# A cross-attention and FFN block on one core: its steps laid out anew, preparation moved to the front

## The chip, the cores and the metric

The program runs on one core of a Trainium2 chip. Five engines work side by side on their own instruction streams and meet at semaphores: TensorE (PE, matmul), VectorE (DVE), ScalarE (ACT), GpSimd (POOL) and SyncE (SP), which here issues nearly all DMA. The metric is the device time of one execution in microseconds (us).

## The reference, cut to what matters

```python
x = x + xattn(layernorm(x), ctx, ctx, mask)      # 8 batches, 256 tokens, width 128, 16 heads of 8
x = x + ffn(layernorm(x))                        # hidden width 384, int32 weights times 1/127
# xattn: Q = q @ wq.T; K = c @ wk.T; V = c @ wv.T
#   softmax(Q K.T / sqrt(8), masked) V, per head; heads joined, @ wo.T
# ffn: (silu(x @ wg.T) * (x @ wu.T)) @ wd.T
```

Everything is float32. Keys are few (256), heads many and narrow: per batch there are 16 score matrices of 256 x 256.

## The kernel before, in words

**What one batch needs.** Layernorm of x (statistics on VectorE, root on GpSimd, normalising), a transpose of it on PE, the projections of K and Q, and of V. K and Q are then split into three bfloat16 parts each, so that scores come out at float32 accuracy from bfloat16 matmuls: part 1 is the rounded value, the rest is rounded again for part 2, and what is left is part 3. The parts are written to DRAM (`to_dram`, L195) and read back laid out by head in 48 rows (`from_dram`, L176): six products of parts by eight dimensions. Row 48 holds the mask, rows 49 and 50 the row maxima that are subtracted.

**Two passes over the scores.** Max scores (`max_scores`, L289) give per head a 128 x 512 PSUM tile whose row maxima VectorE takes (`head_max`, L811). `parts_of_max` splits eight heads' maxima into two bfloat16 parts (on VectorE for batch 0, on GpSimd after that), `turn_max` (L327) transposes them on PE, ScalarE copies them (`copy_max_t`), and SP writes them into the operands (`spread_shift`, L206). Then `scores` (L277) come out with the maximum subtracted, and ScalarE takes the exponential (`exp`, L610). Two PSUM banks each for scores and max scores alternate by head, so the matmul of head k waits until head k-2 has been read.

**Steps.** Step b computes the scores of batch b and, on the other 64 rows of the array at the same time, the max scores of batch b+1. `both(b, k)` (L423) issues the eight matmuls of heads k and k+1. Behind each of the eight `both` of a step stands a slot of other PE work, written out by hand: the product with V in four quads (`times_v`), the turn and projection of the batch before (`turn_pv`, `turn_attn`, `project_attn`), the FFN of the batch two back (`turn_xn2`, `project_gate_up` in three chunks), its last product three back (`project_down`), and the K/Q/V preparation of later batches (`turn_xn1`, `project_k`, `project_q`, `project_v`). Each engine's stream is written in this order, so a waiting instruction holds all behind it. The FFN runs on ScalarE (`gate_tanh`) and VectorE (`hide`, `output`).

**The start.** Batch 0's K and Q pass through DRAM before anything else; `half_from_dram` reads them back by eight heads. A pass of 16 heads (`max_head`) takes batch 0's maxima, with VectorE's statistics of x and K/Q of batches 2 and 3 between. `keep_warm(n)` issues n matmuls whose product is never used.

**Preparation.** Before the change step b prepares K and Q of batch b+4 and V of batch b+3, up to step 3 (V up to step 4). GpSimd normalises x from batch 2 on (L1061) and makes all three parts (`split_kq`, L1075, behind ScalarE's copy `copy_kq`, L654).

## Time and profile before

| | |
|---|---|
| median of 3 runs | 179.77 us (176.56, 182.56, 179.77) |
| profiled execution | 176.79 us, span 175.0 us |
| busy share of the span | PE 92%, DVE 76%, ACT 62%, POOL 37% |
| DMA | 17.06 MB, mean 98 GB/s |
| granted TensorE clock | full in all 40 slices |

The span is the part of an execution that the profile sees; 1.79 us lie around it. Busy time of PE is modelled at its ends. A line such as L813 is a line of the kernel printed above; a group "out<-in" names the tiles. Where a row ends in [0.20 <-DVE neg_max L813], the engine was idle that long before it, and that instruction released it.

### The profile page before, as it was taken

How to read it: one execution, taken by the hardware profiler on the slowest of the kernel's cores; microseconds unless marked ns; L12 is line 12 of the kernel's file. 1: busy time of each engine (PE TensorE's matmuls, PEld its weight loads, DVE VectorE, ACT ScalarE, POOL GpSimd, SP SyncE). 2: the span in 40 equal slices, each digit the busy share in tenths (PEclk: the TensorE clock that was granted, in tenths of full speed). 3: DMA queues.
4: the chain of work that ended last, by engine and by line, in shares of the span. 5: the costliest groups of instructions: out<-in, count | busy, mean ns of one | idle time of the engine just before them, and what ended most of it. 6: DMA issues, size and time to landing. Idle time of an engine off the chain costs nothing.

```text
span 175.0 us, 4267 instructions
## 1 busy us (share of the span) xinstructions
PE 161.1 (92%) x1614; PEld 100.3 (57%) x1614; DVE 133.5 (76%) x314; ACT 109.3 (62%) x230; POOL 65.3 (37%) x112
## 2 busy tenths in 40 slices
PE   5987998899997999999999999999999999999693
PEld 5885544454453566567656555655475557546592
DVE  5772999976888699968897897799689962724763
ACT  3344253885986897667766765786477656765130
POOL 8654299865339707840850006001500230100100
PEclk9999999999999999999999999999999999999999
DMA  4758988593394079008900890188000000100011
GB/s 155 217 154 157 238 217 249 153 192 47 92 217 64 0 199 169 2 4 220 170 11 3 240 154 4 48 226 126 4 2 30 6 0 2 34 2 0 0 62 34
DMA packets 17669, 17.06 MB, mean 98 GB/s; under 512 B 1552, under 2 KB 16144, under 8 KB 16976
## 3 DMA queue, kind: packets, MB, share of 16 engines
q1 hardware_dynamic: 17312, 16.51, 41.2%
q8 instruction: 13, 0.21, 0.5%
q10 hardware_dynamic: 336, 0.27, 0.5%
q14 instruction: 8, 0.07, 0.2%
HBM read 9.24 MB, written 7.34 MB: 95 GB/s over the span
## 4 chain that ended last, share of the span: by engine, by line
PE 62%; DVE 26%; DMA 3%; ACT 3%; issue 2%; POOL 1%; ACTq 0%; SPq 0%; POOLq 0%
DVE neg_max L813 16%; PE pv_bank L344 15%; PE score_bank L284 11%; PE ffn_bank L409 4%; PE ffn_bank L397 4%; PE max_bank L301 4%; PE ffn_bank L400 3%; PE post_bank L385 3%; DMA q_ops<-q_rows 2%; PE post_bank L361 2%; PE pv_bank L432 2%; PE prep_bank L323 2%; DVE x L891 2%; DVE stats L897 2%; PE post_bank L392 2%
## 5 line engine op out<-in xcount | busy, mean ns | idle before, releaser
L813 DVE TENSOR_REDUCE neg_max<-max_bank 128x2 f32<-128x512 f32 x128 | 82.1, 685 | 14.3 <-PE max_bank L301 13.9
L612 ACT ACTIVATE probs<-score_bank 128x512 f32<-128x512 f32 x128 | 70.2, 598 | 18.8 <-PE score_bank L284 18.4
L301 PE MATMUL max_bank<-k_ops,q_ops 49*128 49x256 bf16 x256 | 43.3, 273 | 4.3 <-DVE neg_max L813 2.9
L284 PE MATMUL score_bank<-q_ops,k_ops 51*128 51x256 bf16 x256 | 43.1, 273 | 1.5 <-ACT probs L612 1.0
L344 PE MATMUL pv_bank<-probs,v_ops 128*32 128x256 f32 x480 | 32.5, 385 | 0.0
L284 PEld LDWEIGHTS score_bank<-q_ops,k_ops 51*128 51x128 bf16 x256 | 19.5, 94 | 21.1 <-ACT probs L612 9.7
L301 PEld LDWEIGHTS max_bank<-k_ops,q_ops 49*128 49x128 bf16 x256 | 16.7, 94 | 11.3 <-DVE neg_max L813 7.2
L1094 POOL CAST max_parts<-neg_max 128x16 bf16<-128x16 f32 x14 | 2.7, 196 | 50.9 <-DVE neg_max L813 50.9
L344 PEld LDWEIGHTS pv_bank<-probs,v_ops 128*32 128x32 f32 x480 | 13.7, 109 | 9.8 <-issue 4.2
L1101 POOL TENSOR_TENSOR rstd<-var,minus_half 128x2 f32<-128x2 f32 x8 | 5.6, 703 | 35.6 <-DVE var L910 35.6
L432 PE MATMUL pv_bank<-ident_bf 128*128 128x128 bf16 x166 | 13.7, 237 | 1.9 <-POOL ident_bf L1124 1.9
L432 PEld LDWEIGHTS pv_bank<-ident_bf 128*128 128x128 bf16 x166 | 11.2, 107 | 4.5 <-issue 2.3
L397 PE MATMUL ffn_bank<-xn_t,wff 128*128 128x256 f32 x36 | 11.9, 411 | 0.8 <-DVE hidden L918 0.8
L1066 POOL TENSOR_SCALAR xn<-x_all,moments,rstd 128x128 f32<-128x128 f32 x12 | 9.5, 794 | 6.1 <-PE prep_bank L310 5.9
L685 ACT ACTIVATE tanh<-ffn_bank 128x256 f32<-128x256 f32 x17 | 6.5, 383 | 6.3 <-PE ffn_bank L400 6.3
L400 PE MATMUL ffn_bank<-xn_t,wff 128*128 128x256 f32 x34 | 10.1, 379 | 0.0
L1108 POOL TENSOR_SCALAR xn<-x,moments,rstd 128x128 f32<-128x128 f32 x12 | 9.5, 795 | 0.6
L915 DVE SCALAR_TENSOR_TENSOR gated<-tanh,ffn_bank 128x256 f32<-128x256 f32 x17 | 7.0, 412 | 1.4 <-ACT tanh L685 1.4
L409 PE MATMUL ffn_bank<-wff,hidden 128*128 128x128 f32 x60 | 7.8, 280 | 0.0
L918 DVE TENSOR_TENSOR hidden<-ffn_bank,gated 128x256 f32<-128x256 f32 x17 | 7.2, 424 | 0.6
L409 PEld LDWEIGHTS ffn_bank<-wff,hidden 128*128 128x128 f32 x60 | 7.1, 191 | 0.8 <-DVE hidden L918 0.8
L397 PEld LDWEIGHTS ffn_bank<-xn_t,wff 128*128 128x128 f32 x36 | 5.5, 189 | 3.5 <-DVE hidden L918 2.0
(138 smaller groups left out, 225.1 us busy)
## 6 DMA issues: line engine op xcount, KB each, us to landing
k_ops<-k_rows SPq DMA_DIRECT2D x7, 384.0 KB, 4.8
q_ops<-q_rows SPq DMA_DIRECT2D x7, 384.0 KB, 6.0
k_rows<-kq_parts SPq DMA_DIRECT2D x8, 192.0 KB, 2.1
q_rows<-kq_parts SPq DMA_DIRECT2D x8, 192.0 KB, 2.2
k_rows<-kq_parts SPq DMA_DIRECT2D x8, 128.0 KB, 2.1
q_rows<-kq_parts SPq DMA_DIRECT2D x8, 128.0 KB, 2.1
out<-y SPq DMA_DIRECT2D x7, 128.0 KB, 1.9
wff_int<-w_ff SPq DMA_DIRECT2D x1, 576.0 KB, 6.6
```

Of the source, the lines that this page charges most:

```text
L284: mm = pe.matmul(score_bank[k % 2][:, t * S:(t + 1) * S], rows(k_ops, b, ROWS)[:, k, t * P:(t + 1) * P], rows(q_ops, b, ROWS)[:, k, :], st ...
L301: mm = pe.matmul(max_bank[k % 2][:, t * S:(t + 1) * S], rows(q_ops, b, MAX_ROWS)[:, k, t * P:(t + 1) * P], rows(k_ops, b, MAX_ROWS)[:, k, ...
L344: mm = pe.matmul(to[VCOLS * lane:VCOLS * (lane + 1), g * S:(g + 1) * S], v_ops[b % V_RING][:, t, LANES * g + lane, s], probs[:, (LANES * q ...
L397: return pe.matmul(to[:, 0:S], wff[:, 2 * c], xn2_t[:, :], start=True, stop=True)
L400: pe.matmul(to[:, S:2 * S], wff[:, 2 * c + 1], xn2_t[:, :], start=True, stop=True).then_inc(gate_up, 1)
L409: mm = pe.matmul(to[:, t * P:(t + 1) * P], hidden[:, b % 2, c, t * P:(t + 1) * P], wff[:, 2 * CH + c], start=c == 0, stop=c == CH - 1)
L432: pe.matmul(to[:, 0:P], ident_bf[:, :], ident_bf[:, :], start=True, stop=True)
L612: act.activation(probs[:, k % RING].rearrange("p t s -> p (t s)"), score_bank[k % 2][:, :], ACT.Exp, scale=SCALE).then_inc(probs_ready, 1)
L813: dve.tensor_reduce(neg_max[:, b % 2, :, k], max_bank[k % 2][:, :].rearrange("p (t s) -> p t s", t=TT), AX.X, ALU.max, negate=True).then_i ...
L918: dve.tensor_tensor(hidden[:, b % 2, c], of[:, S:2 * S], gated[:, n % 2], ALU.mult).then_inc(hidden_done, 1)
L1066: ins = pool.tensor_scalar(xn1[:, t], x_all[:, b, t], moments1[:, b, t, 0:1], rstd1[:, n:n + 1], ALU.subtract, ALU.mult)
L1108: ins = pool.tensor_scalar(xn2[:, t], x1[:, b, t], moments2[:, t, 0:1], rstd2[:, t:t + 1], ALU.subtract, ALU.mult)
```

## The change

What it does, by place:

- **Slots.** In every step the four quads of `times_v` stand in slots 0, 2, 4 and 6, alone or with a `turn_max`. `turn_xn2` and `turn_pv` go to slot 1, `turn_attn` and the first gate and up chunk to slot 3, `project_attn` and the second chunk to slot 5, the third chunk to slot 7. `project_down` comes in two halves, slots 1 and 7, in the second half of `prep_bank`; the output of batch b-3 follows in the same step.
- **Preparation.** K/Q of batches 2 and 3 and V of 1 to 3 are projected in the start, batch 4 (and x of 5) in step 0, 5 and 6 (V too, and x of 7) in step 1, 7 in step 2. Steps 3 to 6 have none. K and Q go through `ffn_bank`.
- **Engines.** ScalarE makes part 1 of K and Q as a second reading of the same PSUM bank, and normalises x of batches 4 to 7 as scale and shift, for which GpSimd makes the shift; VectorE normalises batch 2. Three small VectorE forms become `tensor_tensor`.
- **Batch 0** is read back in groups of 4, 4 and 8 heads, K's first two groups before Q's write is waited for. The statistics of batches 4 to 7 come in steps 0 and 1.
- **Buffers.** V in a ring of six, K/Q parts in a ring of four, two of `xn1`, `xn1_t` and `kq_f`; the result is written over `x_all`.
- **Warming.** Between the transpose of batch 1 and the first head 28 matmuls in place of 74; others move.

On VectorE, in the start, from the last statistics ahead of batch 0's maxima (`neg_max` is a head's maximum, `max_parts` their parts). Before:

```order
L827 BN_STATS stats<-x_all 128x6 x2
L833 BN_AGGR moments<-stats 128x2 x2
L838 TENSOR_SCALAR var<-moments 128x2
L813 TENSOR_REDUCE neg_max<-max_bank 128x2 x9
L819 CAST max_parts<-neg_max 128x2x8
L821 TENSOR_TENSOR max_parts<-neg_max,max_parts 128x2x8
L813 TENSOR_REDUCE neg_max<-max_bank 128x2 x5
L827 BN_STATS stats<-x_all 128x6 x2
L833 BN_AGGR moments<-stats 128x2 x2
L838 TENSOR_SCALAR var<-moments 128x2
L813 TENSOR_REDUCE neg_max<-max_bank 128x2 x2
```

Now:

```order
L943 TENSOR_SCALAR xn_0<-x_all,moments,rstd 128x128 x2
L923 BN_STATS stats<-x_all 128x6 x2
L929 BN_AGGR moments<-stats 128x2 x2
L934 TENSOR_TENSOR var<-moments,eps 128x2
L909 TENSOR_REDUCE neg_max<-max_bank 128x2 x9
L915 TENSOR_TENSOR max_parts<-neg_max 128x2x8
L917 TENSOR_TENSOR max_parts<-neg_max,max_parts 128x2x8
L909 TENSOR_REDUCE neg_max<-max_bank 128x2 x7
```

The normalising of batch 2 has come ahead of the pass, the statistics of batch 4 have left it, and the cast has another form.

On ScalarE, in step 1, from the exponentials of heads 2 and 3 (`probs`). Before:

```order
L612 ACTIVATE probs<-score_bank 128x512 x2
L626 ACTIVATE pv_t<-pv_bank 128x512
L612 ACTIVATE probs<-score_bank 128x512 x2
L647 ACTIVATE xn_t<-prep_bank 128x256
L689 ACTIVATE wff<-wff_int 128x384
L612 ACTIVATE probs<-score_bank 128x512 x2
L662 ACTIVATE kq_f<-prep_bank 128x512
L638 ACTIVATE attn_t<-post_bank 128x256
```

Now:

```order
L670 ACTIVATE probs<-score_bank 128x512 x2
L728 ACTIVATE kq_f<-ffn_bank 128x512
L732 ACTIVATE kq_parts<-ffn_bank 128x512
L703 ACTIVATE xn_0<-x_all,shift,rstd 128x128 x2
L670 ACTIVATE probs<-score_bank 128x512 x4
L745 ACTIVATE v_ops<-ffn_bank 128x16x2x8
L713 ACTIVATE xn_t<-prep_bank 128x256
L696 ACTIVATE attn_t<-post_bank 128x256
```

Copy, cast and the normalising of batch 6 now stand in a row ahead of the exponentials of heads 4 to 7.

On PE, in step 4, the slots from the first on; "..." stands for the eight matmuls of a `both`. Before:

```order
L392 MATMUL post_bank<-ident,xn 128x128 x2
L331 MATMUL prep_bank<-ident_bf,max_parts 16x128 x2
L344 MATMUL pv_bank<-probs,v_ops 32x256 x8
...
L409 MATMUL ffn_bank<-wff,hidden 128x128 x6
...
L361 MATMUL post_bank<-ident,pv_t 128x128 x4
L397 MATMUL ffn_bank<-xn_t,wff 128x256
L400 MATMUL ffn_bank<-xn_t,wff 128x256
...
L378 MATMUL post_bank<-ident,attn 128x128 x2
```

Now:

```order
L375 MATMUL pv_bank<-probs,v_ops 32x256 x8
L362 MATMUL prep_bank<-ident_bf,max_parts 16x128 x2
...
L445 MATMUL prep_bank<-wff,hidden 128x128 x3
L427 MATMUL prep_bank<-ident,xn 128x128 x2
L396 MATMUL post_bank<-ident,pv_t 128x128 x4
...
L375 MATMUL pv_bank<-probs,v_ops 32x256 x8
...
L413 MATMUL post_bank<-ident,attn 128x128 x2
L432 MATMUL ffn_bank<-xn_t,wff 128x256
L435 MATMUL ffn_bank<-xn_t,wff 128x256
```

A quad stands alone in slot 2, directly ahead of the slot that `turn_attn` opens.

The diff, cut to what these points name; of the slot lists only the lines that now stand:

```diff
                 sp.wait_ge(done, 1)
                 to_dram(0, 0, part)
-            sp.wait_ge(q_bounced[0], 16 * PARTS)
             sp.wait_ge(k_bounced[0], 16 * PARTS)
             sp.wait_ge(k_filled[0], 1)
-            for g in range(2):
-                half_from_dram(sp, 1, g)
-                half_from_dram(sp, 0, g)
+            heads_from_dram(sp, 1, 0)
+            heads_from_dram(sp, 1, 1)
+            sp.wait_ge(q_bounced[0], 16 * PARTS)
+            sp.wait_ge(q_filled[0], 1)
+            heads_from_dram(sp, 0, 0)
+            heads_from_dram(sp, 0, 1)
+            heads_from_dram(sp, 1, 2)
+            heads_from_dram(sp, 0, 2)
             for part, done in enumerate((k_part1, k_part2, k1_part3)):
...
+                if k in (0, 3, 4, 6, 11, 13, 14, 15):
                     keep_warm(4, pv_bank)
+                if k == 1:
+                    pe.wait_ge(v_ready, 2)
+                    project_v(2, score_bank[0])
+                if k == 2:
+                    pe.wait_ge(q_rest, 1)
+                    project_kq(2)
+                if k == 5:
+                    turn_xn1(3, prep_bank)
+                if k == 7:
+                    pe.wait_ge(part1_done, 1)
+                    project_kq(3)
+                if k == 8:
+                    pe.wait_ge(q_rest, 2)
+                    project_v(3, score_bank[1])
                 if k == 10:
+                    turn_max(0, 0, prep_bank)
+            pe.wait_ge(v_ready, 4)
...
             for b in range(LAST):
                 both(b, 0)
                 if b >= 1:
                     times_v(b - 1, 3, pv_bank)
+                pe.wait_ge(max_t_ready, 2 * b + 1)
+                if b == 2:
+                    pe.wait_ge(xn1_t_ready, 8)
+                if b >= 4:
+                    pe.wait_ge(y_done, b - 3)
+                turn_max(b, 1, prep_bank)
+                if b == 0:
+                    keep_warm(8, pv_bank)
+
                 both(b, 2)
                 if b == 0:
+                    keep_warm(8, pv_bank)
+                if b == 1:
+                    pe.wait_ge(part1_done, 3)
+                    project_kq(5)
+                if b == 2:
+                    pe.wait_ge(part1_done, 5)
+                    project_kq(7)
+                if b >= 2:
                     pe.wait_ge(max_t_ready, 2 * b + 2)
                 if b >= 3:
+                    project_down(b - 3, 0, prep_bank[:, S:2 * S])
+                if b >= 2:
+                    turn_xn2(b - 2, prep_bank)
                 if b >= 1:
                     turn_pv(b - 1)
+
+                both(b, 4)
+                times_v(b, 0, pv_bank)
+
                 both(b, 6)
+                if b == 0:
+                    keep_warm(8, post_bank)
+                if b == 1:
+                    pe.wait_ge(part1_done, 4)
+                    project_v(5, ffn_bank)
+                    pe.wait_ge(max_t_ready, 4)
+                    turn_xn1(6, prep_bank)
                 if b >= 1:
                     turn_attn(b - 1)
+                if b >= 2:
+                    if b == 2:
+                        pe.wait_ge(wff_ready, CH)
+                        pe.wait_ge(part1_done, 6)
+                    project_gate_up(b - 2, 0, ffn_bank)
+
                 both(b, 8)
+                times_v(b, 1, pv_bank)
+                if b >= 2:
+                    pe.wait_ge(xn2_t_ready, b - 1)
+                elif b == 1:
+                    pe.wait_ge(xn1_t_ready, 7)
                 turn_max(b + 1, 0, prep_bank)
+
+                both(b, 10)
+                if b == 0:
+                    turn_xn1(4, post_bank)
+                    pe.wait_ge(part1_done, 2)
+                    project_v(4, ffn_bank)
+                if b == 1:
+                    pe.wait_ge(v_ready, 6)
+                    project_kq(6)
                 if b >= 1:
                     project_attn(b - 1)
                 if b >= 2:
                     pe.wait_ge(hidden_done, CH * (b - 2) + 1)
                     project_gate_up(b - 2, 1, ffn_bank)
+
                 both(b, 12)
+                times_v(b, 2, pv_bank)
+
                 both(b, 14)
+                if b == 0:
+                    pe.wait_ge(v_ready, 5)
+                    project_kq(4)
+                    turn_xn1(5, post_bank)
+                if b == 1:
+                    pe.wait_ge(max_t_ready, 5)
+                    turn_xn1(7, prep_bank)
+                if b in (1, 2):
+                    pe.wait_ge(x1_done, b)
+                    project_v(b + 5, post_bank)
+                if b >= 3:
+                    project_down(b - 3, 1, prep_bank[:, S:2 * S])
                 if b >= 2:
                     pe.wait_ge(hidden_done, CH * (b - 2) + 2)
                     project_gate_up(b - 2, 2, ffn_bank)

...
+            def normalise_x(b):
+                act.wait_ge(shift1_done, b - 3)
+                act.wait_ge(xn1_turned, b - 1)
+                for t in range(TT):
+                    n = TT * b + t
+                    ins = act.activation(xn1[b % 2][:, t], x_all[:, b, t], ACT.Identity, bias=shift1[:, n:n + 1],
+                                         scale=rstd1[:, n:n + 1])
+                ins.then_inc(xn1_done, 1)
...
+                    act.wait_ge(rest_done, b - 3)
+                act.activation(kq_f[b % 2][:, :], ffn_bank[:, :], ACT.Copy)
+                if b >= PARTS_RING:
+                    act.wait_ge(q_bounced[b - PARTS_RING], 16 * PARTS)
+                    act.wait_ge(k_bounced[b - PARTS_RING], 16 * PARTS)
+                act.activation(kq_parts[:, b % PARTS_RING, 0], ffn_bank[:, :], ACT.Copy).then_inc(part1_done, 1)
...
-                dve.tensor_copy(max_parts[:, g, :, 0], of).then_inc(max_part1, 1)
+                dve.tensor_tensor(max_parts[:, g, :, 0], of, of, ALU.max).then_inc(max_part1, 1)
...
-                dve.tensor_scalar(var1[:, TT * b:TT * (b + 1)], moments1[:, b, :, 1], EPS, None, ALU.add)\
+                dve.tensor_tensor(var1[:, TT * b:TT * (b + 1)], moments1[:, b, :, 1], eps[:, :], ALU.add)\
...
+            def shift_of_x(b):
+                pool.wait_ge(rstd1_done, b + 1)
+                for t in range(TT):
+                    n = TT * b + t
+                    ins = pool.tensor_scalar(shift1[:, n:n + 1], moments1[:, b, t, 0:1], rstd1[:, n:n + 1], -1.0,
+                                             ALU.mult, ALU.mult)
+                ins.then_inc(shift1_done, 1)
```

## Rows read from the trace of the kernel before

**Rows 1.** The page: busy per engine (share) xinstructions, and the chain by engine.

```profile
PE 161.1 (92%) x1614; PEld 100.3 (57%) x1614; DVE 133.5 (76%) x314; ACT 109.3 (62%) x230; POOL 65.3 (37%) x112
...
PE 62%; DVE 26%; DMA 3%; ACT 3%; issue 2%; POOL 1%; ACTq 0%; SPq 0%; POOLq 0%
```

**Rows 2.** By stage: length, busy of PE, PEld, DVE, ACT, POOL; clock, DMA share, GB/s.

```profile
28.66:42.94 14.28, 13.50 (x154) 7.33 (x155) 11.80 (x25) 11.30 (x23) 10.19 (x14) 1.00 0.70 169
42.94:58.58 15.64, 13.78 (x157) 7.27 (x154) 12.66 (x30) 12.00 (x26) 8.82 (x14) 1.00 0.50 104
58.58:75.32 16.74, 16.44 (x170) 9.47 (x167) 14.27 (x34) 12.81 (x28) 9.46 (x17) 1.00 0.46 96
75.32:92.52 17.20, 17.00 (x183) 10.74 (x180) 14.45 (x31) 12.54 (x27) 7.93 (x13) 1.00 0.49 103
92.52:109.37 16.85, 16.47 (x176) 9.88 (x173) 14.45 (x31) 11.67 (x25) 3.12 (x7) 1.00 0.48 104
...
126.05:142.73 16.68, 15.90 (x172) 9.37 (x169) 14.80 (x33) 11.35 (x24) 3.12 (x7) 1.00 0.03 11
142.73:175.00 32.27, 27.70 (x228) 19.49 (x224) 15.16 (x48) 14.87 (x34) 1.40 (x2) 1.00 0.06 18
```

**Rows 3.** The chain of waits in the start: start us, us, what.

```profile
9.67 1.64 DMA q_rows<-kq_parts
...
11.71 4.23 DMA q_ops<-q_rows
...
16.48 5.93 DVE neg_max L813 x9
...
22.42 0.99 DVE max_parts L819
...
26.73 0.40 DVE stats L827 x2
...
27.43 0.94 DVE var L838
28.38 1.20 DVE neg_max L813 x2
...
29.60 0.19 DVE max_parts L819
```

**Rows 4.** The timeline of the start: start us, us, engine, line, operation.

```profile
22.41 0.95 POOL L1114 MEMSET v_ops<- 128x1024 f32 x1
...
27.20 1.15 POOL L1088 TENSOR_TENSOR kq_parts<-kq_rest,kq_parts 128x512 bf16<-128x512 f32 x1
27.23 0.70 PE L315 MATMUL prep_bank<-ctx_all,wkq 128*128 128x256 f32 x2
...
27.76 0.59 PE L319 MATMUL prep_bank<-xn_t,wkq 128*128 128x256 f32 x2
...
29.28 1.58 POOL L1066 TENSOR_SCALAR xn<-x_all,moments,rstd 128x128 f32<-128x128 f32 x2
...
29.81 0.17 DVE L821 TENSOR_TENSOR max_parts<-neg_max,max_parts 128x16 bf16<-128x16 f32 x1
```

**Rows 5.** The timeline of step 6, PE.

```profile
133.34 0.27 PE L284 MATMUL score_bank<-q_ops,k_ops 51*128 51x256 bf16 x1 [0.19 <-ACT probs L612]
...
138.34 0.28 PE L301 MATMUL max_bank<-k_ops,q_ops 49*128 49x256 bf16 x1 [0.20 <-DVE neg_max L813]
...
140.67 0.70 PE L397 MATMUL ffn_bank<-xn_t,wff 128*128 128x256 f32 x2 [0.40 <-DVE hidden L918]
```

**Rows 6.** Groups by line and form: xcount, busy us, mean ns, idle before.

```profile
L612 ACT ACTIVATE probs<-score_bank 128x512 f32<-128x512 f32 x128 | 70.2, 598 | 18.8 <-PE score_bank L284 18.4
...
L1081 POOL TENSOR_TENSOR kq_rest<-kq_f,kq_parts 128x512 f32<-128x512 f32 x6 | 6.9, 1156 | 0.5
...
L662 ACT ACTIVATE kq_f<-prep_bank 128x512 f32<-128x512 f32 x6 | 3.6, 597 | 4.4 <-PE prep_bank L319 4.4
...
L675 ACT ACTIVATE v_ops<-prep_bank 128x256 f32<-128x256 f32 x6 | 2.3, 384 | 6.0 <-PE prep_bank L323 6.0
```

More of the change, by code:

```diff
@@ L32 @@
 VCOLS = 32
-V_RING = 4
+V_RING = 6
+PARTS_RING = 4
 WEIGHT_SCALE = 1.0 / 127.0
@@ L92, in build @@
         rstd1 = sb("rstd1", [P, B * TT], F32)
-        xn1 = sb("xn1", [P, TT, D], F32)
-        xn1_t = sb("xn1_t", [P, S], F32)
+        shift1 = sb("shift1", [P, B * TT], F32)
+        xn1 = [sb(f"xn1_{i}", [P, TT, D], F32) for i in range(2)]
+        xn1_t = [sb(f"xn1_t{i}", [P, S], F32) for i in range(2)]
         stats2 = sb("stats2", [P, TT, 6], F32)
@@ L203, in to_dram, with all_to_dram @@
                              bass.AP(of.tensor, of.offset, [of.ap[0], (0, n), of.ap[1]])).then_inc(landed[b], 16)
+            def all_to_dram(b, side):
+                for part, done in enumerate((part1_done, part2_done, part3_done)):
+                    sp.wait_ge(done, b - 1)
+                    to_dram(b, side, part)
             def spread_shift(b, g):
@@ L685, in gate_tanh, with fill_ones @@
                 act.activation(tanh[:, n % 2], of[:, 0:S], ACT.Tanh, scale=0.5 * WEIGHT_SCALE).then_inc(tanh_ready, 1)
+            def fill_ones(ops, filled):
+                act.activation(ops[1][:, :, :].rearrange("p h s -> p (h s)").bitcast(F32),
+                               ident[:, 0:1].broadcast_to([P, HEADS * S // 2]), ACT.Copy, bias=ONES_PAIR, scale=0.0)\
+                    .then_inc(filled[1], 1)
             def convert_weights(c):
@@ L1014, in _ @@
                     hide(b - 2, 1, ffn_bank)
+                if b >= 1:
+                    moments_of_x1(b - 1)
+                    eps_of_x1(b - 1)
+                else:
+                    stats_of_x(6)
+                    moments_of_x(6)
+                    eps_of_x(6)
                 head_max(b + 1, 14)
                 head_max(b + 1, 15)
+                if 3 <= b < LAST - 1:
+                    output(b - 3, prep_bank[:, S:2 * S])
             b = LAST
+            output(b - 4, prep_bank[:, S:2 * S])
             hide(b - 3, 2, ffn_bank)
@@ L1162, in _ @@
                 parts_of_max(b + 1, 1)
+                if b == 0:
+                    split_kq(4)
+                if b == 1:
+                    split_kq(6)
             root_of_x1(LAST - 1)
```

430 lines of the change are left out of this document (206 added, 224 removed).

## The prediction

> **What bounds the kernel now.** I read the page's first part, then the busy times step by step, then the chain of waits, and last the timeline where the chain turns. The page gives PE as the busiest engine, 92% of the span, and 62% of the chain lies on it, 26% on DVE [rows 1]. That average hides three stages, which the windows separate [rows 2].
>
> The first stage ends at 28.66 us, when the first `scores` starts. Its chain is no PE work: a write of batch 0's Q to DRAM begins at 9.67 and takes 1.64, the first read back begins at 11.71 and takes 4.23, and from 16.48 the chain is VectorE alone, one row maximum per head (nine in 5.93, 0.66 each) until 29.58 [rows 3]. Between these maxima VectorE spends 0.99 on a cast of 16 columns, which takes 0.19 the next time, and 1.65 (26.73 to 28.38) on the statistics of x of batch 4, 0.94 of that in an addition to two columns [rows 3]. Both long ones end with a GpSimd instruction: the cast beside a memset that runs 22.41 to 23.36, the addition beside a subtraction that runs 27.20 to 28.35 [rows 4]. So in this pass VectorE stands behind GpSimd for 0.80 and for most of 0.94.
>
> The second stage is steps 0 and 1, 14.28 and 15.64 long, in which no engine is full (PE 13.50 and 13.78, part of it warming matmuls; DVE 11.80 and 12.66; ACT 11.30 and 12.00). The third is steps 2 to 6, 16.68 to 17.20 long with PE at 15.90 to 17.00 and DVE at 14.27 to 14.80 [rows 2]. There PE goes round between score pairs and slot work, and where it stands still is seen in step 6: for an exponential (0.19), for a row maximum (0.20) and for a `hidden` of VectorE (0.40) [rows 5]. These three make the 0.79 by which PE's 15.90 falls short of 16.68. Step 3 carries K, Q, V work for later batches and is 0.52 longer than step 6, step 4 carries V alone and is 0.17 longer [rows 2]. The last stage, batch 7 and the tail, is 32.27.
>
> **The change part by part**, against the profiled execution's 176.79 (its span of 175.00 and 1.79 around it). That run lies near the fastest of the three shown, and 1.7% under their median of 179.77.
>
> *Start, reads in groups.* The first four heads need 96 KB of Q instead of 192, and K's first eight heads are asked for before Q's write is waited for. The Q read still can't be issued before 11.71. Its 4.23 is the duration of K half and Q half together; with K asked for earlier and half of Q in the first group I take 2.9, so 14.6 instead of 15.94, and with what else moves 1.55 for the first maximum (14.9 instead of 16.48). Bounds: nothing, if the reads of that time are limited by their count; or 2.6, if the read takes as little as the 1.64 of the write [rows 3], less than PE can use, since the K/Q transposes and warming still stand ahead.
>
> *Start, VectorE.* The cast becomes a tensor_tensor; the same form is the subtraction behind it, 0.17 [rows 4]. Saved: 0.99 - 0.17 = 0.8. The statistics of batch 4 leave the pass: 1.65. PE pays part of this back: K/Q of batches 2 and 3 and V of both now stand between heads with no VectorE pause over them. One K/Q pair occupies PE from 27.23 to 28.35, 1.12 [rows 4]. VectorE has one head, 0.66, in hand, so each pair shows about 0.55, and the V pieces, shorter, some 0.2 each: 1.4 in all. The sum for the stage is -1.55 - 0.8 - 1.65 + 1.4 = **-2.6**; bounds -1.0 (reads give nothing) and -3.6.
>
> A rule speaks against the cast's saving. At 29.81 that subtraction, with two SBUF inputs, took 0.17 while a GpSimd instruction that reads x was running, 29.28 to 30.86 [rows 4]. The Trainium skill ("SBUF — State Buffer", Who interferes with whom) says that a VectorE instruction with two SBUF inputs contends with a GpSimd instruction that reads SBUF. By that rule the new forms would still stand behind `split_kq`; by the row they do not.
>
> *Step 0.* VectorE takes statistics of three batches instead of one. Unblocked, one costs 0.70 to the addition (26.73 to 27.43) [rows 3] and for the addition about 0.2, as the 0.17 of so small a form [rows 4]: +1.8, 13.6 of 14.28. ScalarE gains one cast (0.60, as its copy), four normalising activations and the like, each priced at the 0.38 of a 128x256 one [rows 6]: +2.1, 13.4 of 14.28. Both stay under the step's length: **0**; bounds -0.7 (VectorE's 13.6) and +1.0.
>
> *Step 1.* Here ScalarE doesn't stay under. To its 12.00 come a second copy and two casts of K/Q (3 x 0.60), two batches normalised (4 x 0.38), one more `xn_t` and one more V (2 x 0.38) [rows 2, 6]: +4.1, 16.1 against a step of 15.64. All exponentials are queued behind these, and PE waits for the exponentials. I take 16.3, **+0.7**. Bounds: -0.3, if such activations overlap; +2.2, if each of two copies also waits 0.73 for PE (4.4 for six) [rows 6]. In this step GpSimd comes to the `max_parts` of batch 2 only behind a split of batch 5 (its longest pass is 1.16 [rows 6]) and the root and shift of batch 7, and `turn_max`, with PE behind it, waits for that; it lies inside this bound.
>
> A GpSimd pass less (the cast that ScalarE takes) is costed at nothing: GpSimd has 3.12 to 9.46 of work per step [rows 2]. Were the cover gone, it would be a term of step 1.
>
> The row for ScalarE's 128x256 forms is 0.38 with constants for scale and bias [rows 6]. The Trainium skill ("ScalarE: Activation LUTs", What ACT_TABLE_LOAD costs) says that each per-partition pointer operand adds about 93 ns; by its figures the normalising activation, which has two, is estimated at 0.48, and step 1 would be 0.4 longer; no run here shows it yet.
>
> *Steps 2 to 6.* Two effects. Prep that leaves: step 3 loses 0.52, step 4 0.17; step 2 keeps a K/Q and a V. Re-laying: PE does the same work, so the most to win is its idle 0.79. What makes it idle is a short slot behind which VectorE isn't ready; now every second slot is one PV quad, and the longer pieces stand between. But VectorE's reciprocal and normalising come in such a short slot, and `turn_attn` opens the next: that will be late next. I take half, **-0.4 a step**; bounds -0.8 (idle gone) and +0.8 (as much again). Five steps: -2.0 - 0.7 = **-2.7**.
>
> *Batch 7 and tail.* Same order, one more output addition under a VectorE that is busy 15.16 of 32.27 [rows 2]: **0**. DRAM writes of K/Q go ahead of `spread_shift` in SP's queue in steps 1 and 2, but its data is wanted only half a step later: 0.
>
> Sum: -2.6 + 0 + 0.7 - 2.7 + 0 = -4.6, so **172.2**. Ends of all bounds: 167.5 and 182.3.
>
> **Rivals.** (a) *ScalarE becomes the bound in steps 0 to 2, slower.* Price: all of its new work on the path (2.1 + 4.1 + 0.6 for step 2's cast = 6.8), and four K/Q copies that each wait 0.73 for PE (2.9): +9.7. Left are the start's -2.6 and -2.3 from steps 3 to 6 (-0.7 - 1.6): 181.6. It decides once a copy, a cast and two normalising activations (1.2 + 0.8) ahead of the next exponential take longer than PE's way back to that score bank. For it: 16.1 against 15.64. Against: PE's way there holds a PV quad and a K/Q pair, and step 0 and 2 have room.
> (b) *VectorE sets the pace of the steps.* 14.8 of 16.68 is its own work and its chains leave gaps; then re-laying gives nothing (-0.7 for the prep), and if the first maximum comes no sooner the start gives 1.0; with +0.7 that is 175.8. For it: idle of PE goes to VectorE in two of three places [rows 5].
> (c) *The new VectorE forms wait all the same*, for a pass of 1.16 in each of the two instructions in the middle of the start: 172.2 + 2.3 = 174.5. Against: 29.81 [rows 4]. This is the rule named above.
> (d) *All idle of PE goes, and step 1 hides its ScalarE work*: -0.4 x 5 more and no +0.7: 169.5. For it: PE has nothing new to do.
> That it doesn't do what it says would be reads in groups that land no sooner; that is the bound of the start, and part of (b).
>
> **How the numbers follow.** Forecast 0.48 (about 170.5 to 174.5), (a) 0.12, (b) 0.16, (c) 0.06, (d) 0.18. 2% of 176.79 is 3.5, about what three runs between 176.56 and 182.56 can tell from no change. Under 173.3 lie (d) and some 0.35 of the forecast: faster 0.53; (b), (c) and the rest of the forecast: same 0.35; (a): slower 0.12. The range 168 to 178 leaves out (a) and the low end of (d); its upper half is wide since runs come out up to 3% above the profiled one.
>
> **What would show it.** First row maximum near 14.9 and last of batch 0 near 27; no VectorE instruction of the start ending with a GpSimd one; steps 2 to 6 at 16.3 each, with `turn_attn` waiting for VectorE; step 1 at 16.3 with ScalarE over 90% busy. It is wrong if exponentials in step 1 hold PE for more than 2 us, if steps 3 to 6 stay at 16.7, or if the granted clock, 1.00 in every window now [rows 2], falls in the start, where 46 warming matmuls fewer run ahead of the first head.

## The result and the profile after

The changed kernel takes 174.62 us (median of 174.08, 174.26, 174.97 and 175.37) against 178.74 for the kernel before on the same chip, a ratio of 0.985 with a 95% interval of 0.982 to 0.988. (Ratios leave out executions over 1.5% above the fastest of their kernel; medians include them.) The forecast was 172.2. Profiled against profiled it is 174.08 against 176.79: 2.7 us gained where 4.6 were forecast.

The windows of the changed kernel by stage (columns as in [rows 2]): the start, steps 0 to 3 and 6, the last stage.

```profile
0.00:27.33 27.33, 22.77 (x182) 15.61 (x183) 20.83 (x54) 13.00 (x25) 19.99 (x35) 0.99 0.71 175
27.33:42.08 14.75, 14.07 (x154) 7.61 (x154) 12.97 (x34) 11.44 (x25) 4.89 (x14) 0.90 0.90 219
42.08:58.74 16.66, 14.33 (x164) 8.26 (x164) 12.64 (x29) 15.40 (x35) 8.51 (x14) 1.00 0.74 178
58.74:74.63 15.89, 15.15 (x166) 8.81 (x166) 12.96 (x29) 13.19 (x30) 8.66 (x13) 1.00 0.66 152
74.63:90.84 16.21, 15.35 (x169) 9.15 (x169) 14.22 (x31) 11.61 (x24) 3.16 (x9) 1.00 0.29 53
...
122.86:138.87 16.01, 15.15 (x170) 9.16 (x169) 14.26 (x32) 11.61 (x24) 3.07 (x8) 1.00 0.03 10
138.87:172.30 33.43, 27.82 (x225) 19.49 (x224) 16.12 (x51) 15.38 (x35) 3.26 (x6) 1.00 0.07 21
```

Against [rows 2], in us (the last column is e7 below, the changed kernel with 38 more warming matmuls, in which the clock did not fall):

| Stage | Before | After | Forecast | Measured | Clock held |
|---|---|---|---|---|---|
| start | 28.66 | 27.33 | -2.6 | -1.33 | -1.33 |
| step 0 | 14.28 | 14.75 | 0 | +0.47 | -0.21 |
| step 1 | 15.64 | 16.66 | +0.7 | +1.02 | +1.03 |
| steps 2 to 6 | 84.15 | 80.13 | -2.7 | -4.02 | -4.07 |
| last | 32.27 | 33.43 | 0 | +1.16 | +1.18 |
| sum | 175.00 | 172.30 | -4.6 | -2.70 | -3.40 |

Four things stand in the trace that the forecast's sum did not have. **The clock falls** between the start and step 0: windows of one us, the clock being the third number from the end.

```profile
26.00:27.00 1.00, 1.00 (x11) 0.54 (x10) 1.00 (x3) 0.00 (x0) 1.00 (x2) 0.93 0.74 189
27.00:28.00 1.00, 1.00 (x12) 0.63 (x10) 0.93 (x3) 0.03 (x1) 0.94 (x2) 0.50 0.87 235
...
29.00:30.00 1.00, 1.00 (x13) 0.68 (x12) 0.30 (x1) 0.30 (x2) 0.00 (x0) 0.50 1.16 344
30.00:31.00 1.00, 1.00 (x15) 0.59 (x11) 0.74 (x2) 0.78 (x2) 0.00 (x0) 0.87 0.81 236
31.00:32.00 1.00, 1.00 (x14) 0.39 (x16) 0.97 (x4) 0.89 (x3) 0.00 (x0) 1.00 0.84 194
```

For some four us PE has the lower of its levels, 1.2 of 2.4 GHz; it is full, and VectorE falls to 0.30 behind it. All four runs of the changed kernel have a mean clock of 0.98 or 0.99, with 1.0 us between the two.

**PE waits for GpSimd in step 1** (timeline): the statistics of batch 7 reach GpSimd at 50.94, and `max_parts` of batch 2 stand behind their root and shift.

```profile
50.94 0.70 POOL L1173 TENSOR_TENSOR rstd<-var,minus_half 128x2 f32<-128x2 f32 x1 [0.85 <-DVE var L934]
51.73 0.50 POOL L1190 TENSOR_SCALAR shift<-moments,rstd 128x1 f32<-128x1 f32 x2
52.17 0.20 POOL L1218 CAST max_parts<-neg_max 128x16 bf16<-128x16 f32 x1
...
52.82 0.27 PE L362 MATMUL prep_bank<-ident_bf,max_parts 128*16 128x128 bf16 x2 [1.08 <-POOL max_parts L1220]
```

**Batch 7 opens with a wait.** The variance of x1 now comes at the end of a step, behind a `hidden`; GpSimd's root and normalising follow it, and the turn of xn waits for them:

```profile
137.73 0.16 DVE L1006 TENSOR_TENSOR var<-moments,eps 128x2 f32<-128x2 f32 x1
137.97 0.71 POOL L1225 TENSOR_TENSOR rstd<-var,minus_half 128x2 f32<-128x2 f32 x1 [6.52 <-DVE var L1006]
138.79 1.58 POOL L1232 TENSOR_SCALAR xn<-x,moments,rstd 128x128 f32<-128x128 f32 x2
...
140.42 0.44 PE L427 MATMUL post_bank<-ident,xn 128*128 128x128 f32 x2 [0.94 <-POOL xn L1232]
```

**The marked waits in a step are as long as before, and the steps are shorter all the same.** Step 6, the only two marked waits of PE:

```profile
124.96 0.27 PE L362 MATMUL prep_bank<-ident_bf,max_parts 128*16 128x128 bf16 x2 [0.42 <-POOL max_parts L1220]
...
129.75 0.44 PE L413 MATMUL post_bank<-ident,attn 128*128 128x128 f32 x2 [0.33 <-DVE attn L965]
```

Together 0.75, where [rows 5] gave 0.79; but PE's busy time fell from 15.90 to 15.15 with the same matmuls. Part of the busy time before was waits. Here are heads 12 and 13 of step 6 of the kernel before, on PE:

```profile
137.64 0.28 PE L284 MATMUL score_bank<-q_ops,k_ops 51*128 51x256 bf16 x1
137.74 0.28 PE L301 MATMUL max_bank<-k_ops,q_ops 49*128 49x256 bf16 x1
...
138.34 0.28 PE L301 MATMUL max_bank<-k_ops,q_ops 49*128 49x256 bf16 x1 [0.20 <-DVE neg_max L813]
...
138.66 0.42 PE L344 MATMUL pv_bank<-probs,v_ops 128*32 128x256 f32 x4
```

From 137.64 to the next work at 138.66 are 1.02; undisturbed, as from 126.05 to 126.59 in that step, such a pair takes 0.54. Of the difference of 0.48 only 0.20 is marked as idle, since the matmul ahead of a wait counts as busy to its modelled end. A second part: a gate and up chunk directly behind a score pair takes 1.06 (136.58 to 137.64 before), behind other slot work 0.96 (133.71 to 134.67 now), and two of a step's three have moved there. The rest is not accounted for piece by piece. The changed kernel has such an unmarked wait too: the pair from 136.22 takes 0.91.

In the pass over batch 0, VectorE's timeline shows the start term by term:

```profile
15.25 1.34 DVE L909 TENSOR_REDUCE neg_max<-max_bank 128x2 f32<-128x512 f32 x2 [0.99 <-PE max_bank L327]
16.86 0.69 DVE L909 TENSOR_REDUCE neg_max<-max_bank 128x2 f32<-128x512 f32 x1 [0.27 <-PE max_bank L327]
18.25 3.33 DVE L909 TENSOR_REDUCE neg_max<-max_bank 128x2 f32<-128x512 f32 x5 [0.69 <-PE max_bank L327]
22.27 0.69 DVE L909 TENSOR_REDUCE neg_max<-max_bank 128x2 f32<-128x512 f32 x1 [0.69 <-PE max_bank L327]
22.88 0.17 DVE L915 TENSOR_TENSOR max_parts<-neg_max 128x16 bf16<-128x16 f32 x1
...
23.23 4.37 DVE L909 TENSOR_REDUCE neg_max<-max_bank 128x2 f32<-128x512 f32 x7
```

First maximum at 15.25 (before 16.48), the cast replaced by 0.17 (before 0.99 [rows 3]), no statistics in between, 1.65 of idle time where V and K/Q were put in, and the last maximum at 27.60 (before 29.58).

### The profile page after: what moved, and what is told of

Its sections match the earlier page's. It is cut to its first block, busy times and chain, and to the rows that moved or that the text cites. A ratio compares the mean times of both kernels' runs of the same rounds, so it can differ in the third digit from the quotient of the medians.

```text
span 172.3 us, 4175 instructions
## 1 busy us (share of the span) xinstructions
PE 155.0 (90%) x1556; PEld 96.4 (56%) x1556; DVE 132.5 (77%) x317; ACT 114.9 (67%) x244; POOL 57.7 (33%) x108
## 3 DMA queue, kind: packets, MB, share of 16 engines
q1 hardware_dynamic: 17440, 16.51, 41.5%
## 4 chain that ended last, share of the span: by engine, by line
PE 35%; issue 23%; DVE 20%; POOL 15%; ACT 5%; POOLq 0%; ACTq 0%
DVE neg_max L909 11%; PE score_bank L309 6%; POOL xn L1232 5%; PE pv_bank L468 5%; PE prep_bank L445 3%; PE max_bank L327 3%; POOL rstd L1225 3%; PE ffn_bank L341 2%; PE pv_bank L375 2%; ACT probs L670 2%; PE ffn_bank L345 2%; POOL max_parts L1220 1%; PE post_bank L396 1%; PE prep_bank L362 1%; POOL rstd L1173 1%
## 5 line engine op out<-in xcount | busy, mean ns | idle before, releaser
L309 PE MATMUL score_bank<-q_ops,k_ops 51*128 51x256 bf16 x256 | 42.2, 276 | 1.5 <-ACT probs L670 1.1
L375 PE MATMUL pv_bank<-probs,v_ops 128*32 128x256 f32 x480 | 32.2, 385 | 0.0
L1225 POOL TENSOR_TENSOR rstd<-var,minus_half 128x2 f32<-128x2 f32 x8 | 5.7, 708 | 58.8 <-DVE var L1006 58.8
L375 PEld LDWEIGHTS pv_bank<-probs,v_ops 128*32 128x32 f32 x480 | 12.7, 109 | 11.1 <-issue 6.1
L468 PE MATMUL pv_bank<-ident_bf 128*128 128x128 bf16 x124 | 12.0, 253 | 1.9 <-POOL ident_bf L1248 1.9
L468 PEld LDWEIGHTS pv_bank<-ident_bf 128*128 128x128 bf16 x124 | 9.5, 116 | 4.6 <-issue 2.5
L432 PE MATMUL ffn_bank<-xn_t,wff 128*128 128x256 f32 x36 | 10.9, 384 | 0.0
L445 PE MATMUL prep_bank<-wff,hidden 128*128 128x128 f32 x60 | 9.2, 290 | 1.6 <-DVE hidden L1014 1.6
L435 PE MATMUL ffn_bank<-xn_t,wff 128*128 128x256 f32 x34 | 10.1, 379 | 0.0
L445 PEld LDWEIGHTS prep_bank<-wff,hidden 128*128 128x128 f32 x60 | 7.5, 191 | 3.5 <-DVE hidden L1014 1.8
L1173 POOL TENSOR_TENSOR rstd<-var,minus_half 128x2 f32<-128x2 f32 x8 | 5.7, 715 | 10.4 <-DVE var L934 10.3
L1207 POOL TENSOR_TENSOR kq_rest<-kq_f,kq_parts 128x512 f32<-128x512 f32 x6 | 6.9, 1157 | 3.8 <-ACT kq_parts L732 3.8
L677 ACT ACTIVATE max_t<-prep_bank 16x256 bf16<-16x256 bf16 x16 | 5.9, 369 | 2.8 <-PE prep_bank L362 2.5
```

What stands on the lines that cost most here:

```text
L309: mm = pe.matmul(score_bank[k % 2][:, t * S:(t + 1) * S], rows(k_ops, b, ROWS)[:, k, t * P:(t + 1) * P], rows(q_ops, b, ROWS)[:, k, :], st ...
L375: mm = pe.matmul(to[VCOLS * lane:VCOLS * (lane + 1), g * S:(g + 1) * S], v_ops[b % V_RING][:, t, LANES * g + lane, s], probs[:, (LANES * q ...
L432: return pe.matmul(to[:, 0:S], wff[:, 2 * c], xn2_t[:, :], start=True, stop=True)
L435: pe.matmul(to[:, S:2 * S], wff[:, 2 * c + 1], xn2_t[:, :], start=True, stop=True).then_inc(gate_up, 1)
L445: mm = pe.matmul(to[:, t * P:(t + 1) * P], hidden[:, b % 2, c, t * P:(t + 1) * P], wff[:, 2 * CH + c], start=c == 0, stop=c == CH - 1)
L468: pe.matmul(to[:, 0:P], ident_bf[:, :], ident_bf[:, :], start=True, stop=True)
```

## The experiments

Runs e1 to e6 and e8 are edits of the changed kernel as it is; the clock still falls in most of their executions, so times are set beside those of the changed kernel at the same mean clock. Where a stage shows the effect, the verdict rests on the stage.

**e1: `max_parts` of batch 2 first.**
```diff
                 if b == 1:
                     split_kq(5)
-                    root_of_x(7)
-                    shift_of_x(7)
                 ...
                 parts_of_max(b + 1, 0)
+                if b == 1:
+                    root_of_x(7)
+                    shift_of_x(7)
```


> Step 1 alone: GpSimd does max_parts of batch 2 (first half) ahead of the root and shift of batch 7. Theory A: the 1.08 us that PE waits at turn_max in step 1 are these 1.3 us of GpSimd and nothing else, so step 1 falls from 16.66 to about 15.6 and the kernel by 1.0 us (0.994 of the changed kernel). Rival B: ScalarE, 15.40 busy of 16.66, is the bound of step 1; then PE waits for exponentials instead, step 1 stays above 16.3 and the kernel moves by less than 0.3 us.

Step 1 is 15.56 (16.66), the wait is gone from PE's timeline, and at a mean clock of 0.98 four executions take 173.1 to 173.9 (changed kernel 175.0 and 175.4); the other two, at 0.933, take 179.6 and 179.9. Theory A: it was GpSimd's order that made step 1 longer than before, and ScalarE's 15.20 of 15.56 still fits. ScalarE is not free, though: PE still waits 0.45 for an exponential at 48.38 and again at 56.13, where the kernel before had one such wait of 0.47 in this step and four for row maxima, 1.03 in all, which are gone.

**e14: normalising on GpSimd** (with the matmuls of e7). `shift_of_x` is replaced by `normalise_x` on GpSimd, and ScalarE's four calls go:
```diff
                     root_of_x(7)
-                    shift_of_x(7)
+                    normalise_x(7)
...
                     copy_kq(6)
-                    normalise_x(7)
```


> x of batches 4 to 7 is normalised on GpSimd again instead of ScalarE, with the 38 warming matmuls. Theory A, the one of the forecast: ScalarE's new work is what lengthens step 1; without 0.87 for each of two batches step 1 falls from 16.66 to about 16.0 and the kernel to 172.5. Rival B: step 1 is longer through GpSimd alone; normalising there takes 1.58 where the shift took 0.50, max_parts of batch 2 come 1.1 later, step 1 grows to 17.5 or more and the kernel to 174.2.

Theory A fell. PE's wait at the same place grows to 2.49, step 1 to 19.66, the median is 174.63. Step 0 became shorter, 13.56 against 14.07: there ScalarE's new work does cost 0.5. What it costs in step 1 this run cannot tell, as the longer wait for GpSimd stands in its place. Step 1 took more than the wait alone, since the clock fell behind it; windows, and PE's row:

```profile
52.86 0.37 PE L362 MATMUL prep_bank<-ident_bf,max_parts 128*16 128x128 bf16 x2 [2.49 <-POOL max_parts L1219]
50.00:52.00 2.00, 0.36 (x8) 0.00 (x0) 0.99 (x2) 0.51 (x2) 1.90 (x3) 1.00 0.98 247
52.00:54.00 2.00, 1.14 (x10) 0.55 (x10) 0.16 (x1) 0.57 (x2) 0.63 (x3) 0.51 1.14 333
...
56.00:58.00 2.00, 2.00 (x17) 1.25 (x19) 0.88 (x4) 1.46 (x3) 0.00 (x0) 0.50 0.03 10
58.00:60.00 2.00, 2.00 (x27) 0.90 (x26) 1.71 (x7) 1.33 (x4) 0.35 (x1) 0.79 0.00 0
```

**e2: the variance of x1 earlier.**
```diff
                     residual(b - 1)
                     stats_of_x1(b - 1)
+                    moments_of_x1(b - 1)
+                    eps_of_x1(b - 1)
                 ...
                     hide(b - 2, 1, ffn_bank)
-                    moments_of_x1(b - 1)
-                    eps_of_x1(b - 1)
```


> The mean and variance of x1 stand directly behind its statistics on VectorE, two row maxima and one hidden earlier. Theory A: the wait of turn_max in slot 0 of steps 3 to 6 (0.42 each) and of turn_xn in front of batch 7 (0.94) both come from GpSimd's root and normalising of x1, which start when the variance comes; they start about 1.5 us earlier, the waits go, steps 3 to 6 fall from 16.01 to 15.6, the last stage from 33.43 to 32.5, the kernel by 2.5 us (0.985). Rival B: VectorE has the same work in another order, hidden comes 0.6 later and PE waits for it at the third gate and up; then only the last stage gains, and the kernel falls by 0.9 us or less.

Rival B. The last stage falls to 32.23, so its 1.16 were this wait. But steps 3 to 6 rise from 16.01 to 16.31: `turn_max` waits no more, and behind the next pair of heads PE waits for `hidden`, which is as late as before.

```profile
109.63 0.91 PE L445 MATMUL prep_bank<-wff,hidden 128*128 128x128 f32 x6 [0.44 <-DVE hidden L1014]
```

At 0.99 and 0.98 it takes 174.3 and 175.1, the times of the changed kernel; two executions that keep the clock take 173.6, and two at 0.93 take 181.1.

**e8: that, and pv turned first in slot 2.**
```diff
+                if b >= 1:
+                    turn_pv(b - 1)
                 if b >= 3:
                     project_down(b - 3, 0, prep_bank[:, S:2 * S])
                 if b >= 2:
                     turn_xn2(b - 2, prep_bank)
-                if b >= 1:
-                    turn_pv(b - 1)
```


> The early variance again, and in slot 2 of a step PE turns pv first and does the down projection behind it, so that the hidden for which it waited 0.44 has 0.5 more. Theory A: with both waits gone steps 3 to 6 fall from 16.31 to about 15.7 and the kernel to 171.5 at a clock of 1.00. Rival B: VectorE, 14.35 busy with chains through PE in between, sets the pace; the wait moves on (to turn_attn or to a row maximum), steps stay at 16.0 or more and the time at 173.

Rival B again: steps of 16.19, and 172.8 and 173.1 in the two executions that keep the clock. The wait for `hidden` is gone, and 0.33 for ScalarE's `max_t` stands in its place; 0.33 for `attn` and twice 0.20 for row maxima were there in e2 too. That VectorE (14.35 busy) and its chains hold the steps near 16 fits this, but no run takes work off VectorE to show it.

**e13: the down projection whole in slot 2** (with the matmuls of e7).
```diff
                     project_down(b - 3, 0, prep_bank[:, S:2 * S])
+                    project_down(b - 3, 1, prep_bank[:, S:2 * S])
...
-                if b >= 3:
-                    project_down(b - 3, 1, prep_bank[:, S:2 * S])
```


> The down projection whole in slot 2 again instead of half in slot 2 and half in slot 14, with the 38 warming matmuls. Theory A: steps 5 and 6 became 0.67 shorter since the slots are now of even length, the halves among them; whole, steps 3 to 6 go from 16.01 back by about half of it, to 16.3, and the kernel from 173.2 to 174.4. Rival B: the gain comes from PV standing alone and from fewer changes between kinds of matmul; steps stay within 0.05 of 16.01 and the kernel within 0.2 of 173.2.

More than theory A: steps 4 to 6 go back to 16.68, to the hundredth what steps 5 and 6 took before. PE again waits for `hidden` at the third gate and up, as in [rows 5]:

```profile
122.33 0.70 PE L432 MATMUL ffn_bank<-xn_t,wff 128*128 128x256 f32 x2 [0.39 <-DVE hidden L1017]
```

The half that moved behind heads 14 and 15 (0.78, from 137.13 to 137.91 in the changed kernel) covers this wait. PV stands alone here as in the changed kernel, so that gains nothing by itself. The kernel takes 177.04; the four steps make 2.5 of the 3.8 lost, and in the profiled execution the clock falls once more in batch 7.

**e3: 20 warming matmuls in the gap before the first head.**
```diff
             project_v(1, score_bank[0])
+            keep_warm(20, pv_bank)
             pe.wait_ge(v_ready, 1)
```


> 20 warming matmuls fill the 1.32 us in which PE stands still ahead of the turn of xn of batch 2 (12.2 to 13.5 us). Theory A: the granted clock of 0.50 from 27 to 31 us comes from the start having fewer matmuls than before; with 20 of the 46 back it stays at 1.00, step 0 falls from 14.75 to about 14.1 and the kernel by 0.7 us (0.996). Rival B: it is the sparse row of heads that decides; then the clock falls at the same place, and the time stays within 0.2 us.

Between the two: mean clocks of 0.979, 0.99 (three) and 1.00 (two), and times of 174.9, 174.0 and 173.3 to 173.7. Fewer falls, not none.

**e7: 38 warming matmuls, in every gap ahead of the first head and behind heads 10 and 12.**
```diff
-            keep_warm(10, pv_bank)
+            keep_warm(16, pv_bank)
             turn_xn1(1, prep_bank)
...
             project_v(1, score_bank[0])
+            keep_warm(20, pv_bank)
...
             turn_xn1(2, post_bank)
-            keep_warm(10, pv_bank)
+            keep_warm(14, pv_bank)
...
                     turn_max(0, 0, prep_bank)
+                    keep_warm(6, pv_bank)
+                if k == 12:
+                    keep_warm(2, pv_bank)
```


> 38 more warming matmuls than the changed kernel, in the places where PE stands still before the first head (9.2, 12.2 and 14.5 us) and behind heads 10 and 12. Theory A: the clock falls because PE stands still in the start; with the gaps filled it stays at 1.00 in most runs, which then take 173.2 to 173.6 us, 0.7 less than the changed kernel. Rival B: the gaps do not decide; the clock falls in as many of the runs as it does with 20 more matmuls (in four of six), and the time is the same as there, 173.9.

Theory A. All five executions have a clock of 1.00 and take 173.16 to 173.48 (0.978 [0.977, 0.980] of the kernel before). Step 0:

```profile
27.33:41.40 14.07, 13.24 (x154) 7.00 (x153) 13.08 (x34) 11.42 (x25) 5.08 (x14) 1.00 0.89 224
```

So the fall of the clock cost 0.7 in step 0 of the profiled execution. The four runs of the changed kernel lie 0.9 to 2.2 above e7's median; how much of that is the clock is not shown.

**e5: four groups of warming matmuls in the pass left out.**
```diff
-                if k in (0, 3, 4, 6, 11, 13, 14, 15):
+                if k in (11, 13, 14, 15):
```


> The four groups of four warming matmuls behind heads 0, 3, 4 and 6 of batch 0 are left out (warming only, no part of the result). Theory A: PE's own row (0.32 a head, 0.33 of warming, 0.64 for V, 1.06 for K/Q) sets the pass in its first half, where VectorE is idle 1.65 us between maxima; without the warming the first scores come 0.5 to 0.8 us sooner, at a clock that stays where it was. Rival B: what PE did in the pass is what keeps the clock; it falls earlier or longer than in the changed kernel (0.50 from 26.9 to 30.9), the mean clock of the runs is under 0.98 and the kernel is 0.5 to 1.5 us slower.

Both are seen. The clock falls in every execution (five at 0.98, one at 0.961), in the profiled one from 20 to 33 us; yet at 0.98 it takes 174.0 to 174.7, 1 us under the changed kernel.

**e10: e7 and e5 together.** 

> The 38 warming matmuls that fill the standstills, and the four groups of four behind heads 0, 3, 4 and 6 left out. Theory A: standing still is what makes the clock fall, so it stays at 1.00, and the pass is 0.6 to 1.0 us shorter: 172.2 to 172.6. Rival B: the clock asks for work in the pass too; it falls as in the run with no such warming, and the kernel takes 174 or more.

Four of six executions keep the clock and take 172.4 to 173.0, as theory A says; in two it falls (174.1 and 177.9). The traces agree: from the start of the first row maximum to the end of the eighth it is 6.33 in e7 and 5.73 in e10, whose profiled execution keeps the full clock up to 21 us. So PE's row does pace the first half of the pass, and the warming matmuls cost 0.6 there and some 0.8 in the whole; without them the clock holds in some executions and not in others.

**e4: batch 0 read in halves.**
```diff
-FIRST_READS = ((0, 4), (4, 8), (8, 16))
+FIRST_READS = ((0, 8), (8, 16))
...
+            sp.wait_ge(q_bounced[0], 16 * PARTS)
+            sp.wait_ge(q_filled[0], 1)
+            for g in range(2):
+                heads_from_dram(sp, 1, g)
+                heads_from_dram(sp, 0, g)
```


> Batch 0 is read in halves again, K and Q in turn, after both writes are waited for; all else as changed. Theory A: the first head waits for its reads, so its maximum starts at about 16.4 instead of 15.25 and the kernel loses 1.1 us (1.006). Rival B: the normalising of batch 2 on VectorE and its turn on PE (13.54) set the first head, and the row of heads is paced by PE; then the first maximum moves by less than 0.5 us and the kernel by less than 0.4.

The price can't be read here. PE stands still 1.32 and then 2.02 ahead of the first head (17.02), the clock is 0.50 from some 18 to 41 us, and the start takes 36.68; only one of six executions escapes it, with 176.95.

```profile
16.00:18.00 2.00, 0.98 (x8) 0.48 (x8) 0.57 (x1) 0.00 (x0) 2.00 (x3) 0.91 1.04 150
18.00:20.00 2.00, 2.00 (x9) 1.18 (x7) 0.84 (x3) 0.55 (x2) 0.25 (x2) 0.50 1.09 290
20.00:30.00 10.00, 10.00 (x37) 4.97 (x38) 4.68 (x7) 4.18 (x6) 3.96 (x5) 0.50 0.50 97
```

**e11: halves, with the matmuls of e7 and 20 more** ahead of the first head (`keep_warm(34, pv_bank)`). 

> Batch 0 read in halves as in the kernel before, with the 38 warming matmuls and 20 more ahead of the first head, so that the clock holds. Theory A: the reads alone set the first head; its maximum comes at 16.5 as in the kernel before instead of 15.4, and the kernel takes 174.3 against 173.2. Rival B: with K asked for only after Q's write, and four reads at once, the first maximum comes at 17 or later, and the kernel loses 2 us: the split is worth more than the 1.55 that the forecast took.

The clock holds in all six. The first maximum comes at 16.47, one us later than in e7 (15.45), and the profiled execution is 1.1 longer (median 174.76 against 173.2). Theory A, though the split is worth more than it looks: Q's projection on PE, which no edit touches, begins at 7.10 in this execution and at 7.85 in that of e7. Counted from there the first maximum comes 1.77 later.

**e6 and e12: the old VectorE forms**, as the changed kernel is, and with the matmuls of e7.
```diff
-                dve.tensor_tensor(max_parts[:, g, :, 0], of, of, ALU.max).then_inc(max_part1, 1)
+                dve.tensor_copy(max_parts[:, g, :, 0], of).then_inc(max_part1, 1)
```
(and the constant `EPS` by `tensor_scalar` for both variances).

> The two VectorE forms are undone (a cast for the first part of the maxima, an addition of a constant for the variance), all else as changed. Theory A: the cast stands again behind the memset of GpSimd that runs 22.8 to 23.7, the pass and the kernel lose 0.7 to 0.8 us, and the additions, beside which GpSimd is idle in steps 0 to 6, cost nothing. Rival B: both forms wait for GpSimd alike (the new addition took 0.54 at 11.05 beside a subtraction), and the kernel moves by less than 0.2.

> The two VectorE forms undone, with the 38 warming matmuls. Theory A: the cast behind GpSimd's memset costs 0.7 us in the pass and nothing takes it back, the kernel takes 173.9 against 173.2. Rival B: PE, which paces the first half of the pass, or a later wait hides it, and the time is within 0.2 us of 173.2.

In e6 the cast ends with GpSimd's memset again:

```profile
23.01 0.89 DVE L915 CAST max_parts<-neg_max 128x16 bf16<-128x16 f32 x1
...
22.92 0.95 POOL L1238 MEMSET v_ops<- 128x1024 f32 x1
```

The form is worth these 0.72. In time it is less clear: three executions of e6 at 0.98 lie on those of the changed kernel, two at 0.971 take 176.6, one at 1.00 takes 174.2; of e12 those at 1.00 take 173.6, 174.0 and 175.3 (and one 775, which nothing here explains) against 173.2. That fits theory A, without proving that the whole 0.72 arrives at the end.

**e9: e7 and e1 together, and the early variance in the last step alone** (`if b == LAST - 1`). 

> The 38 warming matmuls, max_parts of batch 2 ahead of the root of batch 7, and the early variance in the last step alone, so that steps 3 to 6 keep their 16.01. Theory A: the three gains lie in different stages and add up: from 173.2 us, 1.1 in step 1, and 1.2 less 0.3 at the change from step 6 to batch 7, which gives 171.2 (0.967 of the kernel before) at a clock of 1.00. Rival B: what step 1 gains is given back in step 2, whose VectorE has the same work, and one of the gains is lost: 172.2 or more.

Against e7, step 1 is 15.70 (16.67), step 6 16.51 (16.00), batch 7 and tail 32.21 (33.45): 1.7 us from the two edits, where theory A had 2.0. That the profiled execution takes 171.02, what theory A says, is luck: 0.59 of its gain lies in the start, 26.74 against 27.33, since Q's projection begins at 7.13 instead of 7.85, and 0.16 in step 2. The ratio is 0.972 [0.967, 0.976], better than both kernels. The median of 172.11 lies between the theories: at a clock of 1.00 the spans range from 169.2 to 170.2, and two executions (172.16 and 173.07) have 3.0 us outside their span where the others have 1.8 to 2.0.

## Why the forecast was wrong in size

Against the forecast the start came short by 1.27, step 0 by 0.47, step 1 by 0.32 and the last stage by 1.16, while steps 2 to 6 gave 1.32 more. That 174.1 lies within 2 us of 172.2 is in part luck: a term that was too small made up for others that were too large or missing.

*Start, the term of -2.6: half of it did not arrive.* The reads did what was forecast: Q's first read lands 3.0 after its issue at 11.70 (before 4.2, forecast 2.9). The first maximum is only 1.23 earlier instead of 1.55, since Q's projection begins at 7.52 in this execution and at 7.16 in that of the kernel before. The same matmuls stand ahead of it in both, and over the profiled executions it begins between 7.10 and 8.02; counted from there the gain is 1.59. The cast gave the 0.82 forecast, the statistics their 1.65, and PE's insertions cost 1.65 instead of 1.4: with the 1.23, 2.0. The step that failed is that a saving on VectorE was booked at the first `scores`. In the kernel before, PE's row runs from 24.27 to 28.35 without a wait, and what the first `scores` then wait for is the DMA that places the maxima:

```profile
28.66 0.27 PE L284 MATMUL score_bank<-q_ops,k_ops 51*128 51x256 bf16 x1 [0.30 <-DMA q_ops<-max_t]
```

So the 1.65 of statistics, 26.73 to 28.38 [rows 3], were not in their way. PE was there 0.92 ahead of VectorE's last maximum (28.66 and 29.58), now 0.27 (27.33 and 27.60); 0.65 of VectorE's saving does not show in the start. That step 0, which took three statistics on, has it is likely, but not shown.

*The clock, costed at nothing.* The prediction named it among what would make it wrong: 46 warming matmuls fewer ahead of the first head. It fell, for 0.7 us in step 0 (e7) and some 0.3 at the end of the start: from Q's projection to the first `scores` are 19.81 in the changed kernel, and 19.44 and 19.49 in e2 and e8, which have the same start and kept the clock. It should have been a rival with a price.

*Step 0* came out near the forecast apart from the clock (14.07 with it held, -0.21), but not for its reason: e14 shows ScalarE's normalising costing 0.5 there, which other savings hide. *Step 1* was forecast at +0.7 by ScalarE and came out at +1.02 by GpSimd's order, which the prediction had named and folded into the same bound. e1 shows it: with the order mended, and ScalarE at over 90% of the step, step 1 is 0.08 shorter than before. ScalarE's work was also less than summed, 15.40 instead of 16.1. Rival (a) was wrong for the same reason.

*Steps 2 to 6, -2.7 forecast, -4.0 measured.* The mechanism foreseen is there (`turn_attn` waits 0.33 for VectorE), but the most to win was not the marked idle time of 0.79: 0.67 a step went and 0.75 is still marked. The term was mis-sized by reading PE's busy column, which hides waits between matmuls. e13 gives the whole 0.67 of a step to the half of the down projection that covers the wait for `hidden`. The prep that left gave 0.32 more in step 3 and 0.17 in step 4 (0.52 and 0.17 forecast).

*Last stage, 0 forecast, +1.16.* "Same order" was true of PE; VectorE had moved the variance of x1 behind a `hidden`, and what waits for it on GpSimd and PE at the change to batch 7 was not followed (e2, e8, e9: 32.2). Not all of it can be had back: in e9 the earlier variance makes step 6 0.5 longer.

*Rivals.* (b) gave 175.8 with no gain from re-laying, but re-laying was the largest gain. (c) gave 174.5, nearest to the time by accident: the cast's new form beside a memset took 0.17. (d) gave 169.5: its steps 2 to 6 (-4.7) are close to the -4.0 measured, but not the rest. The forecast that no VectorE instruction of the start would end with a GpSimd one failed too: the normalising at 12.39 took 1.00 beside a memset, where it takes 0.60 alone, and one of the new additions 0.54 beside a subtraction that runs from 10.90 to 11.57, where the old form in the kernel before had taken 0.55 (10.69):

```profile
10.90 0.67 POOL L1196 TENSOR_TENSOR kq_parts<-kq_f,kq_parts 128x256 bf16<-128x256 f32 x1 [2.02 <-ACT kq_parts L736]
...
11.05 0.54 DVE L934 TENSOR_TENSOR var<-moments,eps 128x2 f32<-128x2 f32 x1
```

In e5 the subtraction behind the cast, which takes 0.17 at 23.08 in the changed kernel, ends with a GpSimd instruction in the same way:

```profile
23.15 1.11 DVE L917 TENSOR_TENSOR max_parts<-neg_max,max_parts 128x16 bf16<-128x16 f32 x1
...
23.08 1.15 POOL L1207 TENSOR_TENSOR kq_rest<-kq_f,kq_parts 128x512 f32<-128x512 f32 x1
```

By the Trainium skill ("SBUF — State Buffer", Who interferes with whom) a VectorE instruction with two SBUF inputs contends with a GpSimd instruction that reads SBUF and not with one that only writes it. The rows at 11.05, 22.88 and 23.15 agree; the 0.17 at 29.81 [rows 4], beside a GpSimd `tensor_scalar`, does not. So the wait of rival (c) exists; the new cast was free of it where a memset, and not the split, ran beside it.

The eight normalising activations of ScalarE took 487 ns each in the mean, against the 0.38 taken. The estimate from the Trainium skill ("ScalarE: Activation LUTs", What ACT_TABLE_LOAD costs) was 0.48, and the trace agrees with it.

## What to carry to other kernels

Measure waits of a pipelined engine from start to start of its pieces, against the shortest such piece, since a column of busy time hides part of them. Count the length of a stage from a point that the edit cannot move, since here the start shifted by up to 0.9 us between executions. When an order is re-laid, follow each moved producer over every engine to its next consumer, in the last round of the loop too, where nothing stands between them. Warming work that is taken out is a term with a price, and filling an engine's standstills may give back more than the work itself costs.
